# Score maxima carried as entries of the operands, and a token-wise second quantisation

**Trace summary.** How to read it: one execution, slowest core, us unless ns; L and a number is a source line. 1 busy time by engine, 2 the same in 40 slices (tenths; PEclk the granted TensorE clock), 3 DMA queues, 4 the chain that set the end, 5 groups by cost and what they waited for, 6 DMA issues and landing times.

```text
span 458.6 us, 9011 instructions; the slowest of 8 cores (447.1 to 458.6 us)
## 1 busy us (share of the span) xinstructions
PE 357.3 (78%) x3518; PEld 283.4 (62%) x3518; DVE 350.7 (76%) x784; ACT 253.4 (55%) x425; POOL 163.0 (36%) x257
## 2 busy tenths in 40 slices
PE   0688878586748797899899799999979878833337
PEld 0577546355437676688686688888868767622215
DVE  1647888979999755675989984939348698999986
ACT  1545133425135576568576455563745988988643
POOL 3823400765896653101413221222311322244220
PEclk9999879858977999999999999999988999985557
DMA  7994001131332331001324313131440400000002
GB/s 181 250 258 145 1 1 69 47 140 48 93 99 76 105 95 48 1 1 35 82 75 130 97 47 93 36 104 36 113 132 22 117 3 2 24 0 1 1 0 69
DMA packets 32922, 32.97 MB, mean 72 GB/s; under 512 B 5312, under 2 KB 30880, under 8 KB 32880
## 3 DMA queue, kind: packets, MB, share of 16 engines
q1 hardware_dynamic: 32208, 31.34, 24.8%
q10 hardware_dynamic: 672, 1.07, 1.0%
HBM read 12.40 MB, written 1.05 MB: 29 GB/s over the span
## 4 chain that ended last, share of the span: by engine, by line
PE 45%; DVE 35%; ACT 7%; issue 7%; POOL 3%; DMA 2%; SPq 0%; DVEq 0%; POOLq 0%; ACTq 0%
PE banks L1366 7%; PE banks L1403 4%; PE banks L1395 4%; DVE chain_m L777 4%; PE banks L1521 3%; PE banks L1479 3%; DVE chain_arena L914 2%; DVE chain_arena L870 2%; PE banks L1441 2%; PE banks L459 2%; PE banks L1383 2%; PE banks L1442 2%; DVE chain_arena L1075 2%; DMA lmul<-in_l_mult 2%; PE banks L1496 2%
## 5 line engine op out<-in xcount | busy, mean ns | idle before, releaser
L777 DVE TENSOR_REDUCE chain_m<-banks 128x4 f32<-128x512 f32 x64 | 41.5, 684 | 17.9 <-PE banks L1395 17.7
L1751 POOL TENSOR_TENSOR chain_arena<-chain_arena 128x512 bf16<-128x512 f32 x24 | 28.8, 1205 | 47.6 <-ACT chain_arena L1170 47.5
L1395 PE MATMUL banks<-chain_arena 96*128 96x128 bf16 (+1 forms) x384 | 31.4, 229 | 11.0 <-issue 7.9
L1137 ACT ACTIVATE chain_xn<-chain_xa,chain_nm,chain_rs 128x256 f32<-128x256 f32 x48 | 27.6, 632 | 18.7 <-POOL chain_nm L1736 18.4
L1185 ACT ACTIVATE chain_arena<-banks 128x1024 f32<-128x1024 f32 x32 | 32.4, 1022 | 9.6 <-PE banks L1442 9.3
L1395 PEld LDWEIGHTS banks<-chain_arena 96*128 96x128 bf16 (+1 forms) x384 | 25.1, 103 | 17.0 <-issue 10.0
L1441 PE MATMUL banks<-chain_xn,of_max_bf 96*128 96x128 bf16 x256 | 33.2, 223 | 1.4 <-ACT chain_arena L1185 0.6
L1833 POOL TENSOR_TENSOR chain_arena<-chain_arena 128x256 f32<-128x256 f32 x16 | 18.3, 1145 | 43.2 <-DVE chain_arena L1075 43.2
L1442 PE MATMUL banks<-chain_arena 97*128 97x128 bf16 (+1 forms) x256 | 33.1, 222 | 0.0
L1731 POOL TENSOR_SCALAR chain_ng<-chain_sv 128x2 f32<-128x2 f32 x24 | 5.6, 234 | 76.2 <-DVE chain_sv L768 76.2
L1804 POOL TENSOR_TENSOR chain_arena<-chain_arena 128x512 f32<-128x512 f32 x16 | 20.8, 1309 | 23.2 <-DVE chain_arena L914 23.0
(11 more groups left out here) (311 smaller groups left out, 1043.9 us busy)
## 6 DMA issues: line engine op xcount, KB each, us to landing
chain_arena<-chain_arena SPq DMA_DIRECT2D x144, 128.0 KB, 2.4
chain_xn<-in_ctx SPq DMA_DIRECT2D x4, 256.0 KB, 6.6
chain_xa<-in_x SPq DMA_DIRECT2D x4, 256.0 KB, 7.0
late<-in_w1t SPq DMA_DIRECT2D x1, 1024.0 KB, 15.3
f_w2t<-in_w2t SPq DMA_DIRECT2D x1, 1024.0 KB, 17.5
out<-chain_xa SPq DMA_DIRECT2D x4, 256.0 KB, 2.2
wqkv0T<-in_wqkv0T ACTq DMA_DIRECT2D x1, 768.0 KB, 7.9
wihT<-in_whh SPq DMA_DIRECT2D x1, 768.0 KB, 8.0
```

Source lines behind the costliest of these rows:

```text
L777: e.tensor_reduce(m, s.rearrange("p (j o) t -> p j o t", o=2), AX.X, ALU.max, negate=True).then_inc(*c.dve.now(f"{tag}_mx{u}"))
L1137: e.activation(out, source, ACT.Identity, scale=t["rs"][:, b:b + 1], bias=t["nm"][:, b:b + 1]).then_inc(*done(f"{tag}_xn{b}"))
L1395: mm = e.matmul(c.ps[:, i, c0:c0 + T], t["Sq"][0:rows, h, j, b, :], t["Sk"][0:rows, h, j, b, :], start=True, stop=True)
L1751: e.tensor_tensor(flat(t["P" + name][:, 2]), flat(t["r" + name]), flat(t["P" + name][:, 1]), ALU.subtract).then_inc(*c.pool.now(f"{tag}_{n ...
```

**Old kernel.**

| what | before |
|---|---|
| time, median of 2 runs | 459.34 us (459.16 to 459.51) |
| profiled execution, its own time | 460.82 us |
| its span on the slowest core (core 4) | 458.6 us |
| spans of the eight cores | 447.1 to 458.6 us |
| TensorE products busy | 357.3 us (78%) |
| VectorE busy | 350.7 us (76%) |
| ScalarE busy | 253.4 us (55%) |
| GpSimd busy | 163.0 us (36%) |
| mean granted clock of TensorE | 0.900 of full speed |
| chain that ended last | TensorE 45%, VectorE 35%, ScalarE 7%, issue 7% |

**Reference program.**

```python
# a: windowed attention; b: masked cross-attention; f: slots with a GRU; 1: causal attention with a learned bias
score = jnp.einsum('bhqd,bhkd->bhqk', q, k) / 4          # b, 16 heads of width 16; masked by score_mask
x = x + softmax(score) @ v @ Wp.T ...
...
scores = jnp.einsum('bhqd,bhkd->bhqk', q, k)             # x
attn = jax.nn.softmax(scores, axis=-1)
...
def act_quant(x):                                        # g: one scale for each token
    scale = 127.0 / jnp.clip(jnp.max(jnp.abs(x), axis=-1, keepdims=True), 1e-05)
    return jnp.clip(jnp.round(x * scale), -128, 127) / scale
h = bit_linear(x, w1)                                    # act_quant(x) @ weight_quant(w1).T, 256 -> 1024
h = depthwise_conv1d(h.transpose(0, 2, 1), conv_w, conv_b).transpose(0, 2, 1)
h = jax.nn.silu(h)
return bit_linear(h, w2)                                 # 1024 -> 256
```

**Modification.** In blocks b and x the three parts of the transposed maxima are copied by DMA into three further rows of Sq, beside three rows of ones in Sk, and the product with of_max_bf is left out. The maxima are split and transposed for each sequence by itself, in the causal block 1 too, where the product stays. In the MLP the eight tiles of a sequence are transposed into the two PSUM banks, so that tokens lie on partitions; one reduction takes the maximum of sizes, ScalarE scales and rounds with a scale for each partition, VectorE takes the rounding constant off, and eight bf16 transpositions and a copy bring the result back. The ORDER strings of all engines are new.

```diff
+MAX_ROW = {"b": ROWS + 1, "x": ROWS}
...
 def mlp_vector(e, c, k):
...
-    yield from peak_vector(e, c, HT // 2 - 1)
-    e.tensor_tensor(flat(t["amx"]), flat(t["peak"][:, 0]), flat(t["peak"][:, 1]), ALU.max).then_inc(*done("g_ax"))
-    e.tensor_reduce(qs[:, 4, :], ps[:, 0, 0:N].rearrange("p (b f) -> p b f", b=B), AX.X, ALU.max).then_inc(*done("g_ah"))
...
-    for b in range(B):
-        e.tensor_tensor(cv[:, :, b, :], cv[:, :, b, :], spread(ps[:, 1, T * b:T * b + T], 1, HT), ALU.mult).then_inc(*done(f"g_mu{b}"))
+    for b in range(B):
+        e.wait_ge(*pe(f"g_t{b}"))
+        e.tensor_reduce(qs[:, 4, b:b + 1], flat(ps), AX.X, ALU.max, apply_absolute_value=True).then_inc(*done(f"g_ah{b}"))
+        e.wait_ge(*dve(f"g_ah{b}"))
+        e.tensor_scalar(qs[:, 5, b:b + 1], qs[:, 4, b:b + 1], 2e-5, 1.0 / 127, ALU.max, ALU.mult).then_inc(*done(f"g_zh{b}"))
+        e.wait_ge(*dve(f"g_zh{b}"))
+        e.reciprocal(qs[:, 6, b:b + 1], qs[:, 5, b:b + 1]).then_inc(*done(f"g_sch{b}"))
...
         e.wait_ge(*act(f"g_ro{b}"))
-        e.tensor_scalar(t["hq"][:, :, b, :], cv[:, :, b, :], -ROUND, None, ALU.add).then_inc(*done(f"g_r2{b}"))
+        e.tensor_scalar(t["hqT"][:, b], t[f"ro{b}"], -ROUND, None, ALU.add).then_inc(*done(f"g_r2{b}"))
...
 def mlp_scalar(e, c, k):
...
-        e.activation(flat(t["size"][:, at:at + 2 * i + 2 - first]), flat(t["cv"][:, first:2 * i + 2]), ACT.Abs).then_inc(*done(f"g_ab{i}"))
...
+    for b in range(B):
+        e.wait_ge(*dve(f"g_sch{b}"))
+        e.activation(t[f"ro{b}"], flat(ps), ACT.Identity, scale=t["qs"][:, 6, b:b + 1], bias=k["rounder"][:, 0:1]).then_inc(*done(f"g_ro{b}"))
+        yield
+    for b in range(B):
+        e.wait_ge(*pe(f"g_q{b}"))
+        e.copy(t["hq"][:, :, b, :], ps[:, b, :].bitcast(BF16).rearrange("p (m t) -> p m t", t=T)).then_inc(*done(f"g_hq{b}"))
...
 def softmax_tensor(e, c, tag, k, masked=False):
...
+        if v == 2 * B - 1:
+            e.wait_ge(*act(f"{tag}_mT0"))
...
+        if v == 2 * B - 2:
+            e.wait_ge(*dve(f"{tag}_mx{2 * v}"))
+            maxima_tensor(e, c, tag, k, 0)
+            yield
+    maxima_tensor(e, c, tag, k, 1)
...
+        if o == 0:
+            e.wait_ge(c.spread[f"max{b}"], 16 if masked else 32)
...
-                    e.matmul(ps[:, i, c0:c0 + T], own, t["mT"], start=True, stop=False)
-                    mm = e.matmul(ps[:, i, c0:c0 + T], t["Sk"][0:rows, h, j, b, :], t["Sq"][0:rows, h, j, b, :], start=False, stop=True)
+                    mm = e.matmul(ps[:, i, c0:c0 + T], t["Sk"][0:rows, h, j, b, :], t["Sq"][0:rows, h, j, b, :], start=True, stop=True)
...
 def mlp_tensor(e, c, k):
...
+    e.wait_ge(*dve(f"g_si{HT // 2 - 1}"))
+    for b in range(B):
+        if b:
+            e.wait_ge(*act(f"g_ro{b - 1}"))
+        for m in range(HT):
+            mm = e.transpose(ps[:, m // 4, T * (m % 4):T * (m % 4) + T], t["cv"][:, m, b, :], k["ident"][:])
+        mm.then_inc(*done(f"g_t{b}"))
+        yield
+    for b in range(B):
+        e.wait_ge(*act("g_ro1"))
+        e.wait_ge(*dve(f"g_r2{b}"))
+        for m in range(HT):
+            mm = e.transpose(ps[:, b, :].bitcast(BF16)[:, T * m:T * m + T], t["hqT"][:, b, 128 * m:128 * m + 128], k["ident_bf"][:])
+        mm.then_inc(*done(f"g_q{b}"))
...
+        if tag in MAX_ROW:
+            r = MAX_ROW[tag]
+            for b in range(B):
+                e.wait_ge(*c.act.at(f"{tag}_mT{b}"))
+                e.dma_start(t["Sq"][r:r + 3, :, :, b].rearrange("p h j t -> p (h j) t"), t["mT"][:, b]).then_inc(c.spread[f"max{b}"], 16)
+                yield
```

More of the change, by code:

```diff
@@ L114 @@
     "act": """
-        c_c a_xn0 a_xn1 a_xnT a_q a_k a_v a_s a_exp a_fc b_xn0 b_xn1 b_q1 b_k1 b_q2 b_k2 b_mT b_ex0 b_ex1 b_ou0 b_ex2 b_ex3
+        c_c a_xn0 a_xn1 a_xnT a_q a_k a_v a_s a_exp a_fc b_xn0 b_xn1 b_q1 b_k1 b_q2 b_k2 b_mT0 b_mT1 b_ex0 b_ex1 b_ou0 b_ex2 b_ex3
         b_ou1 b_oc f_xn0 f_xn1 f_xnT f_gelu f_e f_giT f_rz f_n f_hc 1_xn0 1_xn1 1_xnT 1_q1 1_k1 1_q2 1_k2 1_v 1_mT0 1_ex0 1_ex1 1_ou0
         1_mT1 1_ex2 1_ex3 1_ou1 1_oc
-        x_xn0 x_xn1 x_xnT x_q1 x_k1 x_q2 x_k2 x_v x_mT x_ex0 x_ex1 x_ou0 x_ex2 x_ex3 x_ou1 x_oc g_xn0 g_xn1 g_q1 g_bc g_xqT g_c0
-        g_c1 g_w1 g_c2 g_c3 g_w3 g_th0 g_c4 g_c5 g_w5 g_th1 g_ab1 g_c6 g_c7 g_w7 g_th2 g_ab2 g_th3 g_ab3 g_ro0 g_ro1""".split(),
+        x_xn0 x_xn1 x_xnT x_q1 x_k1 x_q2 x_k2 x_v x_mT0 x_mT1 x_ex0 x_ex1 x_ou0 x_ex2 x_ex3 x_ou1 x_oc g_xn0 g_xn1 g_q1 g_bc g_xqT g_c0
+        g_c1 g_w1 g_c2 g_c3 g_w3 g_th0 g_c4 g_c5 g_w5 g_th1 g_c6 g_c7 g_w7 g_th2 g_th3 g_ro0 g_ro1 g_hq0 g_hq1""".split(),
     "pos_pool": """
@@ L127 @@
         c_T a_T a_q a_k a_v a_sc0 a_sc1 a_st a_fT a_e0 a_e1 a_e2 a_e3 a_e4 a_e5 a_e6 a_pr b_T b_s0 b_s1 b_s2 b_s3
-        b_s4 b_s5 b_s6 b_s7 b_mT b_t0 b_t1 b_u0 b_t2 b_t3 b_u1 b_uT b_oT b_pr f_T f_h f_lg f_gi f_alT f_rz f_nn f_hT
+        b_s4 b_s5 b_mT0 b_s6 b_s7 b_mT1 b_t0 b_t1 b_u0 b_t2 b_t3 b_u1 b_uT b_oT b_pr f_T f_h f_lg f_gi f_alT f_rz f_nn f_hT
         f_sv f_o 1_T 1_q 1_k 1_v 1_s0 1_s1 1_s2 1_s3 1_mT0 1_t0 1_t1 1_u0 1_s4 1_s5 1_s6 1_s7 1_mT1 1_t2 1_t3 1_u1
-        1_uT 1_oT 1_pr x_T x_q x_k x_v x_s0 x_s1 x_s2 x_s3 x_s4 x_s5 x_s6 x_s7 x_mT x_t0
-        x_t1 x_u0 x_t2 x_t3 x_u1 x_uT x_oT x_pr g_bb g_T g_h0 g_h1 g_h2 g_h3 g_aT g_sb g_o0 g_o1""".split(),
+        1_uT 1_oT 1_pr x_T x_q x_k x_v x_s0 x_s1 x_s2 x_s3 x_s4 x_s5 x_mT0 x_s6 x_s7 x_mT1 x_t0
+        x_t1 x_u0 x_t2 x_t3 x_u1 x_uT x_oT x_pr g_bb g_T g_h0 g_h1 g_h2 g_h3 g_t0 g_t1 g_q0 g_q1 g_o0 g_o1""".split(),
 }
@@ L137 @@
     "pool": (
-        "01p0101101333031131210222010011213103330000312233223023223212021310210301330213202123110231030321021"
-        "2311121030030303220332222"
+        "1103013p31003313033322221110301003233131111022220003231220021022232102322133201130021032122032123301"
+        "130031221020222313300311301301010"
     ),
     "vector": (
-        "ppp01pw3ppp111pppp1p1p1p000ww00w10w1w010ww1w1113ww3w310033310110231010310202233032232030112113130332"
-        "3131122220302002002220022333333233111222202211020121111310011303000012303200321w33331232031310121121"
@@ L144 @@
-        "2212300002003002211111111333333320030000020122112222332032333331100112213222212211031313302200200313"
-        "0033110032123133111221112222101122111101011310101133010011320300330300233230003323023330230230203222"
-        "3022220220022320232332232023322"
+        "p0ppp1pp3wppppp33p3p13p3131ww13w11w3w000ww1w331w3003w303w3130302111001303100101312221122200021230302"
+        "2223232022211332233112001100110000222222223331222110322302031222231331023022111303301200210131223222"
+        "22201003331333332202202222111111110000000330323333311221111w1100220300000332212212120322300113303303"
@@ L147 @@
+        "3121331122110210210020022002223222223232123213120331301033301130133001101330001131000311001330130110"
+        "01033221100"
     ),
     "scalar": (
[L149 to L152, removed]
+        "ppp0pp1pp1ppp1333103p3p3103w3010311w1000202232233323w121121120000w0322232331320313010312012202012321"
@@ L153 @@
+        "0212323130221202131230210230213030122123220312203330131132210112020300013023213212102130320230231221"
+        "231012030310231330312212013121020210203w203031232322312301223120210322101201023103203310313311033010"
+        "011303001312001010310321303101100"
     ),
     "tensor": (
-        "10pppppppp1pp113p0101p0pw010w1w30w011w30311w001113w1302303010202123233323032312130132122022131220120"
-        "1012013013023031031310302312301201320131120230123013210202101323021230203130320213230320123233120102"
@@ L157 @@
-        "1321010123023101020132130101321032031031012013232031232132030132120213131321232121010310213102320203"
-        "110131030210230201302302323231231203020012123023333023222202023032203322"
+        "10pppppppppp13p31333p130pw31013www0w31313w3001333w11300231010102100210203210221203223222220123231321"
+        "3303011303001320102312022132120203201232121201232310232012012312203032102123103023220312131032321011"
+        "2023123020230230132123021013212301201231303202013203123130102102130213203201320212120132032023123023"
@@ L159 @@
+        "1231310313202321301203022103103103101201012103302330301111300100010323213023103311001100"
     ),
     "sync": (
-        "w2w1111110000003333332222221111110000003333332222221111110000330303332222221032"
+        "233333131111100003002322222100w122w222222333333111110100000222222233323313111110003000310102310"
     ),
@@ L188 @@
 NARROW = (("rows_of", 4), ("third", 3), ("bq1_c", KT), ("bk1_c", KT), ("bv1_c", KT), ("bqx_c", KT), ("bkx_c", KT), ("bvx_c", KT),
-          ("b1f", 1), ("bvf", KT), ("fw1", 1), ("fb1", 1), ("fw2", H), ("own", 1), ("of_max", H * B))
+          ("b1f", 1), ("bvf", KT), ("fw1", 1), ("fb1", 1), ("fw2", H), ("own", 1), ("of_max", H))
 CONN = (("cw1", 32), ("cb1", 32), ("cb2", 32), ("cw3", 32), ("cb3", 1), ("pos7", 1), ("of_window", WIN), ("of_head", H), ("cw2", 32 * 32))
@@ L574, in ternary_vector @@
     e.wait_ge(*dve(name + "_mean"))
```

(88 more changed lines are left out.)

47 lines of the change are left out of this document (6 added, 41 removed).

**Outcome.** Slower: a run takes 10.2% more time than it did.

| what | before | after |
|---|---|---|
| time, median | 461.04 us (10 runs) | 508.2 us (11 runs) |
| ratio to before, 95% interval | 1 | 1.1017 (1.0976 to 1.1058) |
| profiled execution, its own time | 460.82 us | 509.31 us |
| span of the slowest core | 458.6 us | 507.3 us |
| TensorE products busy | 357.3 us | 414.4 us |

The kernel became 10% slower. The median of before is here of ten runs and not of two, which is why it differs a little from the one shown further up. VectorE is relieved by 11.1 us as the second quantisation was meant to do, but TensorE, which lost 256 products, is busy 57.1 us longer.

The account below looks back on a forecast made before the run. TensorE was taken to set the pace from 240 to 360 us but no longer to be the limit at the end; 459.3 - 15 (products) - 3 (tail) gave about 441 us, range 431 to 454 us.

Parts of the forecast that it names:

- Takes away work of exactly this engine: From 240 to 360 us TensorE sets the pace, and the change removes TensorE work: 256 products in blocks b and x.
- The 33.2 us of products that add the maxima in blocks b and x, and 15 us of the end for them: Softmaxes b and x: 256 products with the maxima go, 33.2 us of TensorE's busy time; 15 us booked off the end.
- That three or four rows more in the score product are free: Softmaxes b and x: the remaining product grows from 96 or 97 rows to 99 or 100, taken to be free.
- VectorE 9 to 11 us less in the second quantisation: MLP: VectorE loses 8.1 and 9.6 us, gains about 10 us of reductions; some 9 to 11 us less.
- this is worth 3 us of the end: Tail, where TensorE is no longer the limit: the changed second quantisation was booked as 3 us of gain.
- The strongest way to the other side: Transfers and longer chain ends stretch each chain's latency, TensorE idles, clock falls, last chain adds 8 us: about 465 us.

**Why the prediction was wrong.**

**The main cause.** In the causal block TensorE alternates 128 times between an f32 transposition over 128 rows and a small product that adds the maxima to it. Splitting the maxima by sequence cut that product from 96 to 48 rows, and every change between 128 and 48 rows holds TensorE up. With 96 rows back in this one product and all else of the change kept, the kernel took 459.67 us, 0.998 of before; with the product cut to 48 rows and nothing else changed in the kernel before, it took 507.39 us, 1.101 of before. So this one slice makes the whole loss of 10%. Before, a pair of transposition and product started every 0.17 us; with 48 rows it is every 0.42 us at full clock, and the weight load of an instruction, which began 0.06 to 0.11 us ahead of it, begins only together with it. Over 128 pairs that is 128 x 0.25 = 32 us on the engine that sets the pace there. With 80 rows in that product the kernel took 461.69 us and the transpositions their old 23.8 us, so it is a step between two kinds of product. With 48 rows but two transpositions and then two products, half the switches, it took 475.26 us, and the second of two such products started 0.06 us behind the first, so a product of 48 rows is not slow by itself. The Trainium skill, TensorEngine Tiling (Array Packing), section Key Properties, says that a change of tiling mode, as opposed to a change of tile, drains TensorE. The traces agree with a drain at each change: a 48-row product starts 0.26 us behind its transposition where one of 96 rows started after 0.11 us, and the next transposition 0.16 us behind it instead of 0.06 us. That 48 rows select another mode than 80 is how I read it together with them; no view names a mode.

**The clock.** Most of the rest of the 47 us went with a lower clock. While the pairs ran one behind the other the granted clock fell from 1.00 to 0.50 (from 2.4 to 1.2 GHz), though TensorE was listed as busy without a gap; from 300 to 360 us the mean was 0.71 instead of 0.94. At half clock a pair takes 0.62 us. The transpositions' mean of 378 ns, between the 0.33 us of full and the 0.47 us of half clock, puts about a third of the pairs at half: an estimate of some 43 x 0.2 = 9 us. Other work is caught as well: the 32 products of the values took 1.87 us there and 1.01 us elsewhere. About 6 us are left, which I put down to such neighbours; that is a remainder and not a measurement. With half the switches the clock stayed at 1.00 from 240 to 360 us, and the loss of about 15 us is near what the longer distance between pairs gives alone (0.295 instead of 0.17 us, 128 x 0.125 = 16 us). Why the clock falls in the one kernel and not in the other no run shows.

**"Takes away work of exactly this engine": right, but only in blocks b and x.** The prediction costed the change by what the diff removes and adds, and took the split of the maxima by sequence, in the causal block, as free. No sentence of it spoke of that block. This is the step that failed and turned the sign: a term put at nothing measured 47 us. The full diff has 3 * H rows in place of 3 * H * B in an instruction that stands between transpositions, and the prediction didn't ask what that does to them. The step also had its stretch wrong. It argued from 240 to 360 us, where TensorE was busy 114 of 120 us, but of the 33.2 us of products that go only 6.0 us lay there; 12.1 us lay from 120 to 180 us, where TensorE was busy 44.5 of 60 us and so not filled.

**The 33.2 us of products that add the maxima in blocks b and x, and 15 us of the end for them: mis-sized.** The group was read as if it were alone on the engine. It is interleaved with the score products, which are listed with the same 33 us. With these 256 products alone left out of the kernel before, TensorE's busy time fell from 357.3 to 347.8 us on the slowest core (6.3 us in the mean of all eight), and the time from 461.5 to 457.7 us, ratio 0.991 (0.988 to 0.994): 4 us, a quarter of what was booked.

**That three or four rows more in the score product are free: right.** 99 and 100 rows took 21.6 us for 256 products, against 20.6 us for 96 and 97 rows in the kernel without products of the maxima.

**VectorE 9 to 11 us less in the second quantisation: right.** Its busy time went from 350.7 to 339.6 us, and the eight reductions took 9.8 us where 10 were forecast. That this is worth 3 us of the end was not confirmed. With 96 rows put back, the whole rest of the change, with its orders, gives 0.998 of before (0.995 to 1.001). In that kernel the MLP's 64 f32 and 64 bf16 transpositions took 11.3 and 6.0 us of TensorE, and TensorE was busy 14.9 to 18.3 us from 430 us on, over the eight cores, where it had been 10.0 to 12.8 us. The clock between 120 and 180 us was 0.60 to 0.71 where it had been 0.86 to 0.89. Which of these, or the transfers or the new orders, eats the 4 us of the products and the relief of VectorE was not isolated and stays open.

**The strongest way to the other side: not this one.** It foresaw longer latencies through the transfers and a long last chain, 465 us. With 96 rows put back, the transfers and the longer chain of steps stay in place and the kernel took 459.67 us, so they cost at most the few us that the rest of the change gave.

**What to carry to other kernels.**

Before a matmul is made smaller, look at what runs on either side of it: a product of 48 rows between transpositions of 128 rows cost 0.25 us more for each pair at full clock and, with the clock that fell, 10% of the kernel, while 80 or 96 rows cost nothing that shows, so pad the small one (here with the other sequence's rows and a column that picks) or put equal ones together. Price a group of interleaved instructions by the distance between starts in the timeline, never by its busy time, which its neighbour may be listed with too. And when an untouched line doubles its time, read the instructions between which it stands.

**What the runs showed that I had not expected.**

- TensorE's cost of an instruction depends on its neighbour's rows: the same f32 transposition, 128 times, took 23.8 us beside 96 or 80 rows and 48.4 us beside 48 rows.
- In the same stretch, 300 to 360 us, TensorE is listed as busy 60.0 of 60 us with 402 products at a granted clock of 0.71 in the kernel after, and 56.9 of 60 us with 616 products at 0.94 in the kernel before. The number of instructions in a stretch told what the busy time did not.
- The granted clock fell to 0.50 during a stretch listed as wholly busy, and it stayed at 1.00 when the switches were halved.
- The 16 interleaved products of one score step start 0.055 us apart, each listed with 0.22 us: taking eight away saves about 8 x 0.055 = 0.44 us, and not the listed time of their group.
- In the kernel before, a product over 64 rows started 0.31 us behind one over 128 rows, where one over 96 rows starts after 0.22 us: the cost was there to be read before the change.
